# Second attention: POOL asks for the expert rows ahead of splitting the next queries and keys

## The chip, the cores and the metric

One core of a Trainium2 chip. The metric is the device time of one execution of the program, in microseconds; three runs of the kernel before have a median of 2298.01 us (2296.57 to 2299.47). The engines are TensorE (PE), VectorE (DVE), ScalarE (ACT), GpSimd (POOL) and SyncE (SP), which here only issues DMAs.

## What is computed

Two layers over x of shape (16, 256, 128). Each layer is x + attention(norm(x)) + experts(norm(x)). The change lies in the second layer's attention, with relative positions, while the rows of that layer's experts are added to the same tiles:

```python
pe_k = rel_emb_k[dist]
pe_v = rel_emb_v[dist]
q = q / jnp.sqrt(jnp.asarray(hd, x.dtype))
score = jnp.einsum('bhqd,bhkd->bhqk', q, k) + jnp.einsum('bhqd,qkd->bhqk', q, pe_k)
attn = jax.nn.softmax(score, axis=-1)
ctx = jnp.einsum('bhqk,bhkd->bhqd', attn, v) + jnp.einsum('bhqk,qkd->bhqd', attn, pe_v)
...
x = x + _L1_attn_ref(xn, ...) + _L1_ffn_ref(xn, ...)
```

There are 16 heads of 8 columns; `dist` is the distance of two positions, clipped at 64. The experts (top 2 of 8) have been computed by a stage before; what is left for this stage is to fetch, for each token, the rows of its two experts, scale them by the gates and add them.

## The kernel before, in words

The stages run one after another: norm, dense experts and attention of the first layer, then norm, gates, tables and experts of the second, and last `attn1_stage`, which the change touches. It handles 32 tiles of 128 queries, two per batch element, one per step. Step s has i = s mod 4; `it` is the half of the element (0 in even steps, 1 in odd ones), `par` the parity of the element. The first four steps are written out, the other 28 are a loop of four steps, run seven times. Each step has eight slots `hp`, one per pair of heads. Each engine has its own instruction queue, in an order written out by hand, and semaphores tie the queues together.

In each slot TensorE computes key scores of this step (line 1214), relative scores of the next step (line 1205), and transposes of the probabilities (line 1224); in slots 2 to 7 also the values of the step before (lines 1241, 1253, 1261). ScalarE keeps the relative scores (line 1331) and takes exponentials (line 1336). VectorE adds scores and band (line 1398). SP sends the relative scores to memory in four quarters (line 1528, `send_band`) and fetches them back skewed (line 1537, `fetch_band`).

A second chain feeds the steps. In slot 6 of an odd step TensorE projects queries and keys of the element after the next (`project_qk`, line 906); ScalarE keeps them (lines 915 to 917); POOL splits them into three bf16 parts (`split_qk`: lines 928, 934, 928, 934, 928); SP sends the parts (`send_parts`, line 941) and in the next, even step stacks them in three fills (`fill`, lines 953 and 955, five DMAs each). SP's order in an even step is: fill 0, which first waits until the parts have been sent, send quarter 0 of the next step, fetch quarter 3 of this step, fill 1, send 1, fetch 0, fill 2, send 2, fetch 1, send 3, fetch 2. In slot 0 of the following odd step TensorE waits for all fifteen DMAs of the three fills before the relative scores of line 1205. In slot 7 of an even step it projects the values of the element (`project_v`, line 1198), from a copy of x that POOL made in the odd step before (`copy_x`, line 1491).

The third chain is the expert rows. For step s POOL copies the two indices per token (line 1496), does a tiny multiply (line 1499) and issues two indirect DMAs of 128 rows of 128 floats each (line 1501, `gather(s)`); ahead of this it waits until VectorE has combined step s-1, since there is only one buffer. VectorE adds the rows at the end of step s+2 (`combine`, line 1428), ahead of the next step's scores. POOL's order in a step before the change:

```python
def step(r, i):
    it, par = tile_of(i)
    if it == 1:
        copy_x(r * 2 + par + 1)
        split_qk(nc.gpsimd, pool, front, one, r * 2 + par + 2, stacked[1 - par], (r + 1 + par) * STACK)
    if tiles_behind(r, i) >= 2:
        gather(r * 4 + i - 2)
```

`tiles_behind` is i in the first four steps and 2 later, so steps 0 and 1 gather nothing. After the last step POOL runs `gather(30)` and `gather(31)`, and VectorE the picks, combines and divisions that are left.

Of the kernel before, what the change touches and what calls it, by code (L numbers as in the profile page):

```python
# [235 lines left out]
def bc(ap, axis, n):  # L236

    shape = list(ap.shape)
    shape.insert(axis, n)
    return ap.unsqueeze(axis).to_broadcast(shape)  # L240
# [639 lines left out]
STACK = 16 * PARTS * (2 + PARTS)  # L880
# [39 lines left out]
def split_qk(ops, eng, front, one, n, free, count):  # L920

    sm, prt, low = front.sm, front.prt, front.low
    eng.wait_ge(sm["qk_ready"], n + 1)
    eng.wait_ge(free, count)
    src = front.qkf
    for k in range(PARTS):

        ins = ops.tensor_tensor(prt[:, k, :, :], src[:, :, :], bc(one[:, :].to_broadcast([P, T]), 1, 3), ALU.mult)  # L928
        if k == PARTS - 1:
            ins.then_inc(sm["split"], 1)  # L930
        else:
            ins.then_inc(sm["pool_step"], 1)
            eng.wait_ge(sm["pool_step"], n * 4 + 2 * k + 1)
            ops.tensor_tensor(low[:, :, :], src[:, :, :], prt[:, k, :, :], ALU.subtract).then_inc(sm["pool_step"], 1)  # L934
            eng.wait_ge(sm["pool_step"], n * 4 + 2 * k + 2)
            src = low
# [178 lines left out]
def attn1_stage(nc, front, x_all, xnT_all, a, gates, slot_ids, ident, one, bias_q, bias_k, bias_v, rel_st, tabs, pick, fold, ones_row):  # L1115
# [7 lines left out]
    with Pool(nc) as m:  # L1123
# [28 lines left out]
        stacked = [sm["stacked0"], sm["stacked1"]]  # L1152
# [4 lines left out]
        def steps(eng, step):  # L1157

            for i in range(4):
                step(0, i)  # L1160
            with eng.Fori(1, B // 2) as r:
                for i in range(4):
                    step(r, i)

        def tile_of(i):

            i %= 4
            return i % 2, i // 2
# [10 lines left out]
        def tiles_behind(r, i):  # L1179

            return 2 if not isinstance(r, int) else i

        with nc.Block() as block:
# [302 lines left out]
            @block.gpsimd  # L1486
            def _(pool):
                def copy_x(n):

                    pool.wait_ge(sm["v_done"], n)  # L1490
                    nc.gpsimd.tensor_copy(xb[:, :], xnT_all[:, bass.ds(n * T, T)]).then_inc(sm["xb_ready"], 1)

                def gather(s):

                    pool.wait_ge(sm["combined"], s)
                    nc.gpsimd.tensor_copy(ids[:, :, :], slot_ids[:, :, bass.ds(s, 1)]).then_inc(sm["ids_ready"], 1)
                    pool.wait_ge(sm["ids_ready"], s + 1)

                    nc.gpsimd.tensor_tensor(pool_taker[:, :], one[:, :], one[:, :], ALU.mult)
                    for k in range(2):  # L1500
                        nc.gpsimd.indirect_dma_start(  # L1501
                            out=rows[:, k, :], out_offset=None, in_=a["eo"],
                            in_offset=bass.IndirectOffsetOnAxis(ap=ids[:, k, :], axis=0)).then_inc(sm["rows_in"], 16)

                def step(r, i):
                    it, par = tile_of(i)
                    if it == 1:

                        copy_x(r * 2 + par + 1)
                        split_qk(nc.gpsimd, pool, front, one, r * 2 + par + 2, stacked[1 - par], (r + 1 + par) * STACK)  # L1510
                    if tiles_behind(r, i) >= 2:
                        gather(r * 4 + i - 2)

                pool.wait_ge(sm["loaded"], 16 * 4)
                pool.wait_ge(sm["cleared"], 1)
                copy_x(0)
                steps(pool, step)
                gather(last - 1)
                gather(last)
# [158 lines left out]
```

## Time and profile before

| | us |
|---|---|
| median of 3 runs | 2298.01 |
| the profiled execution, its own time | 2297.36 |
| its span, first to last instruction | 2295.70 |
| mean granted TensorE clock over the span | 0.881 |

The profile is that of one execution. In the rows of timelines the columns are start and duration in us, engine, line, operation, output <- inputs and count; in brackets stands the idle time of the engine ahead of it and what ended that. "issue" is time in which the engine waited for nothing that the profile shows. PEclk is the granted TensorE clock as a share of full speed.

### The profile page before, as it was taken

How to read it: one execution, taken by the hardware profiler on the slowest of the kernel's cores; microseconds unless marked ns; L12 is line 12 of the kernel's file. 1: busy time of each engine (PE TensorE's matmuls, PEld its weight loads, DVE VectorE, ACT ScalarE, POOL GpSimd, SP SyncE). 2: the span in 40 equal slices, each digit the busy share in tenths (PEclk: the TensorE clock that was granted, in tenths of full speed). 3: DMA queues.
4: the chain of work that ended last, by engine and by line, in shares of the span. 5: the costliest groups of instructions: out<-in, count | busy, mean ns of one | idle time of the engine just before them, and what ended most of it. 6: DMA issues, size and time to landing. Idle time of an engine off the chain costs nothing. (4 is left out here: it accounts for less than half of the span.)

```text
span 2295.7 us, 41554 instructions
## 1 busy us (share of the span) xinstructions
PE 1827.4 (80%) x13308; PEld 1365.0 (59%) x13308; DVE 887.0 (39%) x2802; ACT 769.9 (34%) x2089; POOL 442.4 (19%) x621
## 2 busy tenths in 40 slices
PE   3799999999999999405999986676777777777775
PEld 3567777777777777303555545455555555555553
DVE  3323333333333333540222214354444444445452
ACT  1332222222222222101222226355545454545552
POOL 1001111111111111175000001222222222222222
PEclk9999999999999999556999997788778787878887
DMA  1009100000000000042222216666555555656563
GB/s 52 31 0 79 33 0 0 0 0 0 0 0 0 0 0 0 1 114 92 82 93 91 83 47 190 169 166 167 164 158 163 158 163 158 167 158 174 171 171 102
DMA packets 249060, 195.00 MB, mean 85 GB/s; under 512 B 81395, under 2 KB 237902, under 8 KB 248901
## 3 DMA queue, kind: packets, MB, share of 16 engines
q1 hardware_dynamic: 240070, 179.07, 30.0%
q0 software_dynamic: 5376, 12.44, 1.9%
q10 hardware_dynamic: 3456, 1.57, 0.3%
q8 instruction: 76, 1.25, 0.2%
q14 instruction: 82, 0.67, 0.1%
HBM read 113.56 MB, written 79.31 MB: 84 GB/s over the span
## 5 line engine op out<-in xcount | busy, mean ns | idle before, releaser
L1336 ACT ACTIVATE a1Pm<-a1Pm,a1nmx 128x256 f32<-128x256 f32 x512 | 254.3, 501 | 187.1 <-DVE a1nmx L1398 187.0
L1398 DVE CUSTOM_DVE_ANT_0 a1Pm<-a1ps_S,a1Sb 128x256 f32<-128x256 f32 x512 | 195.8, 420 | 226.2 <-issue 221.7
L587 DVE TENSOR_TENSOR a0MT<-a0ps_M,mask 128x384 f32<-128x384 f32 x256 | 142.8, 558 | 314.1 <-PE a0ps_M L500 314.1
L551 ACT ACTIVATE a0qk<-a0ps_qk 128x512 f32<-128x512 f32 x128 | 76.5, 597 | 427.1 <-PE a0ps_qk L476 427.1
L1331 ACT ACTIVATE a1Rt<-a1ps_R 128x384 f32<-128x384 f32 x264 | 128.9, 488 | 230.7 <-PE a1ps_R L1205 218.7
L846 DVE TENSOR_TENSOR f1hid<-f1ge,f1ps_b 128x512 f32<-128x512 f32 x96 | 66.0, 687 | 286.4 <-PE f1ps_b L788 270.4
L1224 PE MATMUL a1ps_T<-ident,a1Pm 128*128 128x128 f32 x1024 | 173.5, 297 | 0.2 <-ACT a1Pm L1336 0.2
L1273 PE MATMUL a1ps_c<-a1w_out,a1cT 128*128 128x128 f32 x64 | 18.9, 387 | 188.1 <-DVE a1cT L1413 188.1
L584 DVE TENSOR_TENSOR a0AT<-a0ps_A,mask 128x384 f32<-128x384 f32 x256 | 130.9, 553 | 65.7 <-PE a0ps_A L485 65.7
L498 PE MATMUL a0ps_M<-a0AT 128*128 128x256 f32 x512 | 153.6, 382 | 0.0
L476 PE MATMUL a0ps_qk<-xnT_all,a0w_qk 128*128 (+1 forms) x512 | 145.1, 406 | 2.5 <-POOL a0w_qk L453 2.5
L453 POOL TENSOR_TENSOR a0w_v<-a0w_in,one 128x128 f32<-128x128 f32 x128 | 51.3, 401 | 435.5 <-PE a0ps_v L492 435.5
L796 PE MATMUL f1ps_o<-f1wo,f1hid 128*128 128x128 f32 (+1 forms) x768 | 117.6, 301 | 19.7 <-DVE f1hid L846 17.9
L1224 PEld LDWEIGHTS a1ps_T<-ident,a1Pm 128*128 128x128 f32 x1024 | 128.1, 155 | 2.8 <-ACT a1Pm L1336 0.5
L1205 PE MATMUL a1ps_R<-rel_st,a1stk 72*128 72x192 bf16 x528 | 97.1, 270 | 39.8 <-ACT a1Rt L1331 15.7
L1273 PEld LDWEIGHTS a1ps_c<-a1w_out,a1cT 128*128 128x128 f32 x64 | 12.9, 252 | 192.8 <-DVE a1cT L1413 192.8
L1214 PE MATMUL a1ps_S<-a1stk 72*128 72x256 bf16 x512 | 110.3, 301 | 20.1 <-issue 20.1
L1241 PE MATMUL a1ps_X<-a1PT,tabs 128*128 128x256 f32 x384 | 123.3, 470 | 0.0
L796 PEld LDWEIGHTS f1ps_o<-f1wo,f1hid 128*128 128x128 f32 (+1 forms) x768 | 100.1, 198 | 38.5 <-DVE f1hid L846 18.9
L499 PEld LDWEIGHTS a0ps_M<-a0AT 128*128 128x128 f32 x512 | 97.6, 191 | 13.3
L787 PE MATMUL f1ps_a<-f1xT,f1w 128*128 128x512 f32 x192 | 103.4, 621 | 0.7 <-issue 0.7
L476 PEld LDWEIGHTS a0ps_qk<-xnT_all,a0w_qk 128*128 128x128 f32 x512 | 87.8, 191 | 23.2 <-issue 2.9
(248 smaller groups left out, 3455.2 us busy)
## 6 DMA issues: line engine op xcount, KB each, us to landing
skew<-a1Rt SPq DMA_DIRECT2D x132, 384.0 KB, 3.8
a1Sb<-skew SPq DMA_DIRECT2D x131, 384.0 KB, 4.2
a1stk<-parts SPq DMA_DIRECT2D x102, 192.0 KB
f1w<-in_L_ffn_w_kernel SPq DMA_DIRECT2D x32, 344.0 KB
parts<-a1prt SPq DMA_DIRECT2D x18, 576.0 KB
a1stk<-parts SPq DMA_DIRECT2D x153, 64.0 KB
f1wo<-in_L_ffn_wo_kernel SPq DMA_DIRECT2D x16, 320.0 KB
slots<-zeros SPq DMA_DIRECT2D x8, 512.0 KB, 15.2
```

The lines of the kernel that those rows point to most:

```text
L476: ins = nc.tensor.matmul(ps_qk[:, i, :], w_qk[:, i, :], xnT_all[:, bass.ds(b * T, T)], start=True, stop=True)
L498: nc.tensor.matmul(ps_M[h][:, 0:T], AT[h][:, 0:P], AT[h][:, 0:T], start=True, stop=True)
L584: nc.vector.tensor_tensor(AT[h][:, :], ps_A[h][:, 0:HB], mask[:, :], ALU.mult).then_inc(A_ready, 1)
L587: nc.vector.tensor_tensor(MT[h][:, :], ps_M[h][:, 0:HB], mask[:, :], ALU.mult).then_inc(M_ready, 1)
L787: nc.tensor.matmul(ps_a[u % 2][0:n, :], w0[i][:, u * P:u * P + n], xT[i][:, :], start=True, stop=True).then_inc(a_done, 1)
L796: ins = nc.tensor.matmul(ps_o[i][:, s, :], hid[0:n, c, s * P:(s + 1) * P], wo[i][0:n, c, :], start=(c == 0), stop=(c == HC - 1))
L1214: ins = nc.tensor.matmul(ps_S[hp % 2][:, n, :], stk[par][:, 0, h, it * P:(it + 1) * P], stk[par][:, 1 + it, h, :], start=True, stop=True)
L1224: ins = nc.tensor.transpose(ps_T[k % 2][:, n, jt, :], Pm[:, place(2 * k + n), jt * P:(jt + 1) * P], ident[:, :])
L1241: ins = nc.tensor.matmul(ps_X[k % 2][:, n, :, :], tabs[:, t, :], PT[it][:, jt, :, ig * GI:(ig + 1) * GI], start=(q == 0), stop=(q == len(u ...
L1331: nc.scalar.activation(Rt[:, hp, :, :], ps_R[:, :, :].rearrange("p n c -> p c n"), ACT.Copy).then_inc(sm["R_ready"], 1)
L1336: nc.scalar.activation(Pm[:, place(h), :], Pm[:, place(h), :], ACT.Exp, bias=nmx[it][:, h:h + 1], scale=-1.0, accum_out=den[it][:, h:h + 1 ...
L1398: nc.vector.tensor_tensor_reduce(out=Pm[:, place(h), :], in0=ps_S[hp % 2][:, n, :], in1=bias_of(it, hp, n), scale=-1.0, scalar=3.0e38, op0 ...
```

## The change

In POOL's step the split of the next queries and keys moves behind the gather. The copy of x stays first, and nothing else changes; the projection of the next queries and keys stays in slot 6 of TensorE's odd step.

```diff
@@ -1507,9 +1507,11 @@
                     if it == 1:
 
                         copy_x(r * 2 + par + 1)
-                        split_qk(nc.gpsimd, pool, front, one, r * 2 + par + 2, stacked[1 - par], (r + 1 + par) * STACK)
                     if tiles_behind(r, i) >= 2:
                         gather(r * 4 + i - 2)
+                    if it == 1:
+
+                        split_qk(nc.gpsimd, pool, front, one, r * 2 + par + 2, stacked[1 - par], (r + 1 + par) * STACK)
```

## Rows read from the trace of the kernel before

**Rows 1.** The page, engines over the whole span: busy us, share, instructions.

```profile
PE 1827.4 (80%) x13308; PEld 1365.0 (59%) x13308; DVE 887.0 (39%) x2802; ACT 769.9 (34%) x2089; POOL 442.4 (19%) x621
```

**Rows 2.** Waits, 1330 to 2250 us: engine, line, releaser, us in total, times, longest.

```profile
DVE x_all L1428 <- DMA a1rows<-eo,a1ids: 178.7, 14, 13.2
...
PE a1ps_R L1205 <- DMA a1stk<-parts: 13.5, 4, 7.6
```

**Rows 3.** Timeline of POOL at the end of one odd step.

```profile
1697.69 1.47 POOL L928 TENSOR_TENSOR a1prt<-a1qkf,one 128x768 bf16<-128x768 f32 x1 [20.09 <-ACT a1qkf L917]
...
1704.21 1.47 POOL L928 TENSOR_TENSOR a1prt<-a1low,one 128x768 bf16<-128x768 f32 x1
1705.62 0.19 POOL L1496 COPY a1ids<-slot_ids 128x2 uint32 x1
...
1707.55 0.96 POOL L1501 DMA_INDIRECT a1rows<-eo,a1ids  x1 [0.30 <-issue]
```

**Rows 4.** Timeline of VectorE, the same place.

```profile
1710.30 0.35 DVE L1428 SCALAR_TENSOR_TENSOR x_all<-a1rows,gates,x_all 128x128 f32 x1 [12.38 <-DMA a1rows<-eo,a1ids]
...
1715.34 0.06 DVE L1395 MEMSET a1taker<- 1x1 f32 x1 [4.18 <-issue]
```

**Rows 5.** Timeline of TensorE: first, second and last of 16 projections (line 906).

```profile
1424.90 1.10 PE L906 MATMUL a1ps_p<-xnT_all,a1w_in 128*128 128x256 f32 x4 [0.47 <-issue]
...
1477.01 1.10 PE L906 MATMUL a1ps_p<-xnT_all,a1w_in 128*128 128x256 f32 x4 [0.47 <-issue]
...
2251.46 1.13 PE L906 MATMUL a1ps_p<-xnT_all,a1w_in 128*128 x4 [0.39 <-DVE a1X L1407]
```

**Rows 6.** Timelines, pair from 1424.90: VectorE in slot 6, TensorE in slot 0.

```profile
1447.57 0.42 DVE L1398 CUSTOM_DVE_ANT_0 a1Pm<-a1ps_S,a1Sb 128x256 f32<-128x256 f32 x1 [5.97 <-issue]
...
1457.64 0.50 PE L1205 MATMUL a1ps_R<-rel_st,a1stk 72*128 72x192 bf16 x2 [4.67 <-DMA a1stk<-parts]
```

**Rows 7.** Windows: stretch, us, busy us (instructions) by engine, PEclk, DMA share, GB/s.

```profile
1424.90:1435.30 10.40, 10.23 (x94) 8.17 (x95) 6.53 (x32) 9.44 (x32) 7.66 (x6) 1.00 0.26 78
...
1448.00:1457.60 9.60, 4.80 (x44) 3.44 (x44) 4.89 (x26) 2.97 (x11) 0.40 (x1) 0.50 0.96 230
...
1457.64:1477.01 19.37, 18.90 (x148) 14.96 (x148) 9.84 (x40) 11.81 (x40) 0.00 (x0) 0.75 0.55 163
...
1735.30:1753.37 18.07, 16.77 (x149) 12.48 (x147) 11.45 (x54) 11.80 (x39) 0.40 (x1) 0.91 0.57 169
2015.40:2031.79 16.39, 15.10 (x149) 11.26 (x147) 11.36 (x54) 11.67 (x39) 0.40 (x1) 1.00 0.63 185
```

**Rows 8.** Timelines, first pair: SP's band sends and first fill, TensorE in slot 0.

```profile
1379.56 4.76 SPq L1528 DMA_DIRECT2D skew<-a1Rt  x4
...
1386.19 0.92 SPq L953 DMA_DIRECT2D a1stk<-parts  x2
...
1409.17 0.50 PE L1205 MATMUL a1ps_R<-rel_st,a1stk 72*128 72x192 bf16 x2 [7.59 <-DMA a1stk<-parts]
```

**Rows 9.** Timelines, pair from 1424.90: POOL's split and next copy, VectorE's combine.

```profile
1433.87 1.47 POOL L928 TENSOR_TENSOR a1prt<-a1low,one 128x768 bf16<-128x768 f32 x1
...
1450.17 0.73 DVE L1428 SCALAR_TENSOR_TENSOR x_all<-a1rows,gates,x_all 128x128 f32<-128x128 f32 x2
...
1452.61 0.40 POOL L1491 COPY a1xb<-xnT_all 128x256 f32<-128x256 f32 x1 [14.34 <-PE a1ps_p L1198]
```

**Rows 10.** Timeline of SP, the same pair: the first fill's start.

```profile
1438.17 0.78 SPq L953 DMA_DIRECT2D a1stk<-parts  x2
```

**Rows 11.** Timelines of the tail: POOL's last split, VectorE's last combines and picks.

```profile
2260.52 1.47 POOL L928 TENSOR_TENSOR a1prt<-a1low,one 128x768 bf16<-128x768 f32 x1
...
2266.51 0.35 DVE L1428 SCALAR_TENSOR_TENSOR x_all<-a1rows,gates,x_all 128x128 f32 x1 [12.28 <-DMA a1rows<-eo,a1ids]
...
2276.87 0.69 DVE L1407 TENSOR_TENSOR a1X<-a1ps_p,pick 128x512 f32<-128x512 f32 x1 [0.36 <-PE a1ps_p L1241]
...
2283.48 0.74 DVE L1428 SCALAR_TENSOR_TENSOR x_all<-a1rows,gates,x_all 128x128 f32<-128x128 f32 x2
```

## The prediction

> **What bounds the kernel now.** I read first the page's engine shares: TensorE's matmuls fill 80% of the span [rows 1], which says little about the stage that the change touches. So I went to the waits of that stage, the second attention with its 32 tile steps. There VectorE waits 14 times in line 1428 for the expert rows, 178.7 us in all and about 12.8 us each [rows 2]. A fifteenth wait, in the last step, comes up under the tail. One wait in each odd step: that is the pattern to explain, and the timelines of POOL and VectorE do it. POOL sits idle for 20.09 us until ScalarE has the next queries and keys, splits them in five instructions, and only then starts the gather (1705.62), whose rows land for VectorE at 1710.30 after 12.38 us of waiting [rows 3, 4]. The rows that VectorE waits for could have been asked for 20 us earlier; they stand behind the split in POOL's queue. Undoing that is what the diff does.
>
> How far this helps depends on the loop that is closed next. A pair of steps (odd, then even) has a chain of its own: project the next queries and keys in slot 6 of the odd step, keep, split, send the parts, stack them in three fills during the even step, and only then may TensorE start slot 0 of the next odd step, whose slot 6 projects again. From the second projection (1477.01) to the sixteenth (2251.46) lie 14 such pairs and 774.45 us, 55.3 us each [rows 5].
>
> **One pair of this very trace has no gather wait**: the one from 1424.90 to 1477.01, whose odd step has no rows to add yet. It took 52.11 us [rows 5]. The time that VectorE did not wait was waited elsewhere: VectorE stood 5.97 us in slot 6 (the row puts it down to issue; what it waits for there is the band's last quarter, whose fetch stands in SP's queue behind the first fill, and that waits for the split); then TensorE waited 4.67 us for the stacked operands [rows 6]. While that happened the DMA engines were 0.96 busy [rows 7]. Two later pairs, too, already have a wait for the stack, 1.2 us together (13.5 less 4.67 and the first pair's 7.59) [rows 2, 6, 8], with the gather wait still there. So the wait removed is largely parallel to a transfer chain that is nearly as long.
>
> **The change part by part.** It moves, in each odd step, the gather of POOL (copy of the ids, a small multiply, two indirect DMAs) ahead of the split's five instructions. Nothing is added or removed, SP's queue keeps its order and TensorE's slot 6 keeps its projection.
>
> The gather itself, moved: from the copy to the last issue's end about 2.9 us of POOL (1705.62 to 1708.51) [rows 3]. They go into the 20.09 us in which POOL idles before the split, so they cost nothing; with that cover gone they would delay the split by 2.9 us. The moved gather waits for the combine of the step before. In the pair without a wait that combine (1450.17, 0.73 us) ended before POOL's next copy of x (1452.61, which waits for the values' projection) [rows 9], so the gather can start at once, and the split queued behind it is not held. Its rows then land well before the combine at the step's end: slot 0 to slot 6 alone take 16 us or more [rows 7], a gather 4.7 (below).
>
> The gather's transfers, moved: two of 64 KB, now in the last fill's landing instead of after the split. At that stretch's 230 GB/s [rows 7] 128 KB take 0.57 us; the bounds are 0 (it fits in gaps) and 0.57 us, and I take 0.3.
>
> The new pair, worked out. Projection to the split's end: 1424.90 to 1435.34, 10.4 us [rows 5, 9]. Split's end to the first fill's issue: 1435.34 to 1438.17, 2.8 us [rows 9, 10]. First fill to the release of TensorE: 1438.17 to 1457.64, 19.5 us [rows 6, 10], and 0.3 for the gather: 19.8. Slot 0 of the odd step to its slot 6: this depends on TensorE's granted clock, which has fallen in the wait before it. Steps of today took 16.39 us at a granted clock of 1.00 (four of them, 16.39 to 16.41), 18.07 at 0.91 (eight, 18.06 to 18.17), and the one after the wait for the stack 19.37 at 0.75 [rows 7]. The lower end is 16.4 (no loss of clock). The upper end scales today's loop step to 0.75: the loss from 1.00 to 0.91 is 1.68 us, 25/9 of it is 4.7, so 21.1. I take 19.0, near the 19.37, since its preceding wait is the one that the change would make every time. Sum: 10.4 + 2.8 + 19.8 + 19.0 = 52.0 us a pair. For 14 pairs that is 728.0 against 774.45, a gain of 46.5 us.
>
> At the loop's end VectorE also idles 4.18 us (charged to issue) at the start of an even step [rows 4]. I cost it at nothing: VectorE has 5.97 us of waiting in slot 6 of that step [rows 6], and this covers it. Without that cover it would cost 4.2 us in each second pair, 7 × 4.2 = 29 us.
>
> The tail, after the last projection: the 12.28 us wait goes [rows 11], but gather 30 stays behind the split, which ends at 2261.99. A gather takes 4.7 us from copy to landing (1705.62 to 1710.30) [rows 3, 4], so its rows come at 2266.7, after the last pick (2277.56 less 12.28, 2265.3). Its combine ends at 2267.4, gather 31 lands about 4.9 later, and the last combine ends at 2273.0 instead of 2284.2 [rows 11]: a gain of 11 us. What is late there next is that pair of gathers in a row.
>
> Together 57.5 us. Against the profiled execution's 2297.36 us (span 2295.70 and 1.66 around it) this gives 2239.9; the median of the runs stands 0.65 above that execution, so 2240.5 us.
>
> **One rule against it.** The split used to run while VectorE stood still; now VectorE works beside it. In the pair without a wait it did so already: VectorE was busy 6.53 of 10.40 us, and a split instruction took 1.47 us, the same 1.47 as beside an idle VectorE [rows 3, 7, 9]. The Trainium skill, GPSIMD Engine Reference, section Specifications, says that POOL and VectorE share their SBUF interfaces and contend where VectorE reads two SBUF inputs or runs in a two-port mode. By that rule the split would stretch and the chain with it; by the row it does not, and the sum keeps 10.4.
>
> **The rivals.** First, the whole wait is won: the stack is never late, and 178.7 + 12.28 us go, less 1.3 in the tail. Time: 2297.36 - 189.7 + 0.65 = 2108 us. For it speaks the wait table, where it is the longest wait of VectorE for a transfer [rows 2]; against it that the pair without the wait took 52.11 us, with TensorE waiting on the stack [rows 5, 6]. Chance 0.05.
>
> Second, slower: the three fills take longer, because the even step now runs ahead and its band transfers fall into the same burst. Price: the very first pair, with four sends of the band issued close ahead of it, needed 1386.19 to 1409.17, 22.98 us, for the three fills [rows 8]. With 0.57 for the gather and a late clock (20.2 us, between 19.37 and 21.1) a pair is 10.4 + 2.8 + 23.55 + 20.2 = 56.95, 14 of them 797.3, 22.9 more than now, less 11 in the tail: 2310 us. It decides once a pair passes 56.4 us (785.5 / 14 = 56.1 is break-even with the tail, plus 4.6 / 14). Against it: the burst of the first pair came from a standing start. Chance 0.05.
>
> Third, POOL is slowed by VectorE: if the split stood still in VectorE's busy share, 6.53 / 10.40 of 8.0 us (1697.69 to 1705.68) [rows 3], it would be 5.0 us longer, a pair 57.0, and the time 2240.5 + 70 = 2310 us. The equal durations speak against it. It is what the rule of the Trainium skill's GPSIMD Engine Reference, section Specifications, would do here. Chance 0.01.
>
> Fourth, the change does not do what it says: the early gather still comes late, held by the combine that it waits for, and the time stays at 2298. The order of combine and copy in the pair without a wait [rows 9] speaks against it. Chance 0.02.
>
> **How the numbers follow.** The forecast case has 0.87. Its own ends: 10.4 + 2.8 + 19.5 + 16.4 = 49.1 a pair gives 2200 us, and 10.4 + 2.8 + 20.1 + 21.1 = 54.4 gives 2274. The range cuts both ends a little, since their terms would have to err together: 49.7 to 54.0 a pair, 2208 to 2268 us. About 0.2% (4.6 us) is what a measurement of this kernel can tell from no change. Faster: 0.87 + 0.05 = 0.92; same: 0.02; slower: 0.05 + 0.01 = 0.06.
>
> **What would show it.** Right: VectorE's wait in line 1428 all but gone; TensorE's wait for the stacked operands in line 1205 up from 13.5 us to some 60 us over 14 pairs; a wait of VectorE of some 6 us in slot 6 of each even step, for the band's last quarter; projections 50 to 54 us apart. The first pair, 52.11, unchanged. Wrong: no wait for the stack and a pair under 48 us (the fills were not the limit), fills longer than 21 us, a split instruction longer than 1.5 us, or a gather that starts late in the odd step.

## The result, and the profile after

The changed kernel takes 2246.95 us (median of 10 runs, 2233.78 to 2257.27) against 2299.95 us of the kernel before (10 runs): a ratio of 0.9768, with an interval of 0.9743 to 0.9794. The forecast was 2240.5 us, in a range of 2208 to 2268.

| | before | after |
|---|---|---|
| the profiled execution, us | 2297.36 | 2251.69 |
| its span, us | 2295.70 | 2250.10 |
| first projection (line 906), us from the span's start | 1424.90 | 1430.28 |
| second projection | 1477.01 | 1481.67 |
| sixteenth projection | 2251.46 | 2214.24 |
| the 14 pairs between, us each | 55.32 | 52.33 |
| sixteenth projection to the end of the last combine | 32.76 | 24.30 |

So the 45.7 us between the two executions are 41.9 us of the 14 pairs and 8.5 us of the tail, less 4.7 us by which the changed kernel's second projection came later. Those 4.7 us are not the change's: the first projection came 5.4 us later already, ahead of the first step in which the order on POOL matters.

The waits of the stage (1330 to 2250 us: engine, line, releaser, us in total, times, longest) answer to [rows 2]. The 178.7 us of line 1428 are gone from the list; what stands there now:

```profile
PE a1ps_R L1205 <- DMA a1stk<-parts: 94.5, 16, 7.6
DVE a1taker L1395 <- DMA a1Sb<-skew: 64.3, 22, 9.2
...
PE a1ps_c L1273 <- DVE a1cT L1413: 21.4, 12, 2.6
```

TensorE waits for the stacked operands in line 1205, once in each pair, 94.5 us where it was 13.5. VectorE waits for band transfers. Most of the wait was not won, it changed its place. POOL's timeline in one odd step, which answers to [rows 3], shows the order turned round:

```profile
1769.03 0.18 POOL L1496 COPY a1ids<-slot_ids 128x2 uint32 x1
...
1771.03 0.96 POOL L1501 DMA_INDIRECT a1rows<-eo,a1ids  x1 [0.30 <-issue]
1794.75 1.47 POOL L928 TENSOR_TENSOR a1prt<-a1qkf,one 128x768 bf16<-128x768 f32 x1 [22.76 <-ACT a1qkf L917]
1796.29 1.64 POOL L934 TENSOR_TENSOR a1low<-a1qkf,a1prt 128x768 f32<-128x768 f32 x1
...
1801.28 1.47 POOL L928 TENSOR_TENSOR a1prt<-a1low,one 128x768 bf16<-128x768 f32 x1
```

The gather starts at 1769.03, 23 us before the projection, in a stretch in which POOL has nothing else to do. VectorE's timeline of the same pair answers to [rows 4, 6]:

```profile
1765.29 0.06 DVE L1395 MEMSET a1taker<- 1x1 f32 x1 [3.10 <-DMA a1Sb<-skew]
...
1794.90 1.47 DVE L1428 SCALAR_TENSOR_TENSOR x_all<-a1rows,gates,x_all 128x128 f32 x1
1796.51 1.56 DVE L1428 SCALAR_TENSOR_TENSOR x_all<-a1rows,gates,x_all 128x128 f32 x1
...
1801.82 1.01 DVE L1436 COPY a1rrep<-a1rden 128x128 f32<-128x128 f32 x1
```

The combine waits for nothing now, but it takes 1.47 and 1.56 us where it took 0.35; the last section comes back to this. The first row is the wait for the band's last quarter in the even step's slot 6. SP's and TensorE's timelines follow the chain of the same pair, and answer to [rows 5, 6, 10]:

```profile
1751.00 0.34 SPq L941 DMA_DIRECT2D parts<-a1prt  x1
1755.08 0.78 SPq L953 DMA_DIRECT2D a1stk<-parts  x2
...
1766.64 2.15 SPq L955 DMA_DIRECT2D a1stk<-parts  x3
```

```profile
1774.02 0.50 PE L1205 MATMUL a1ps_R<-rel_st,a1stk 72*128 72x192 bf16 x2 [5.30 <-DMA a1stk<-parts]
...
1792.21 1.13 PE L906 MATMUL a1ps_p<-xnT_all,a1w_in 128*128 x4 [0.39 <-DVE a1X L1407]
```

From the sending of the parts to the release of TensorE pass 23 us; the issue of the fills' last DMA ends at 1768.79, and TensorE is released 5.2 us later. The windows (stretch, us, busy us by engine, PEclk, DMA share, GB/s) answer to [rows 7]:

```profile
1774.02:1792.21 18.19, 17.80 (x147) 14.04 (x148) 9.64 (x40) 11.67 (x39) 0.00 (x0) 0.80 0.60 181
...
1672.14:1688.46 16.32, 15.94 (x147) 12.62 (x148) 9.63 (x40) 11.64 (x39) 0.00 (x0) 0.90 0.62 189
1755.08:1774.02 18.94, 11.69 (x151) 8.40 (x151) 10.30 (x45) 8.01 (x27) 2.67 (x5) 0.92 0.87 219
```

The DMA engines are 0.87 busy from the first fill to the release. The first two rows are odd steps, from slot 0 to slot 6: at a granted clock of 0.80 one takes 18.19 us, at 0.90 one takes 16.32.

### The profile page after: what moved, and what is told of

Read it like the earlier page. It is cut to its first block and busy times, and to the rows that moved or that the text cites. A ratio compares the mean times of both kernels' runs of the same rounds, so it can differ in the third digit from the quotient of the medians.

```text
span 2250.1 us, 41554 instructions
## 1 busy us (share of the span) xinstructions
PE 1860.0 (83%) x13308; PEld 1393.5 (62%) x13308; DVE 936.9 (42%) x2802; ACT 771.2 (34%) x2089; POOL 441.7 (20%) x621
## 3 DMA queue, kind: packets, MB, share of 16 engines
q10 hardware_dynamic: 3456, 1.57, 0.3%
## 5 line engine op out<-in xcount | busy, mean ns | idle before, releaser
L1205 PE MATMUL a1ps_R<-rel_st,a1stk 72*128 72x192 bf16 x528 | 103.6, 285 | 133.0 <-DMA a1stk<-parts 94.5
L1224 PE MATMUL a1ps_T<-ident,a1Pm 128*128 128x128 f32 x1024 | 189.8, 317 | 0.2 <-ACT a1Pm L1336 0.2
L1205 PEld LDWEIGHTS a1ps_R<-rel_st,a1stk 72*128 72x128 bf16 x528 | 53.4, 110 | 161.0 <-issue 94.7
L1224 PEld LDWEIGHTS a1ps_T<-ident,a1Pm 128*128 128x128 f32 x1024 | 141.2, 167 | 3.1 <-ACT a1Pm L1336 0.5
L1214 PE MATMUL a1ps_S<-a1stk 72*128 72x256 bf16 x512 | 115.3, 312 | 19.4 <-issue 19.4
L484 PE MATMUL a0ps_A<-a0qk 64*128 64x256 f32 x512 | 91.3, 430 | 11.0 <-ACT a0qk L551 11.0
```

Of the source, the lines that this page charges most:

```text
L1205: ins = nc.tensor.matmul(ps_R[:, n, :], stk[par][:, 0, 2 * hp + n, it * P:(it + 1) * P], rel_st[:, it, :], start=True, stop=True)
L1214: ins = nc.tensor.matmul(ps_S[hp % 2][:, n, :], stk[par][:, 0, h, it * P:(it + 1) * P], stk[par][:, 1 + it, h, :], start=True, stop=True)
L1224: ins = nc.tensor.transpose(ps_T[k % 2][:, n, jt, :], Pm[:, place(2 * k + n), jt * P:(jt + 1) * P], ident[:, :])
```

## The experiments

The theory: projection, split, sending of the parts, the three fills, slot 0 and slot 6 form one closed loop, and what the change wins is only the part of the gather wait that this loop does not take back. The rivals: the engines' own work or the queues' order sets the pace (1), the order on POOL has a value of its own (2), the wait in slot 6 is on the path (3).

To compare them, the chain of each pair is cut in four, with times from the timelines of TensorE, POOL and SP: **a**, from the projection's start to the end of the split's third multiply; **b**, from there to the first fill's issue; **c**, from there to TensorE's first relative scores of the next odd step; **d**, from there to the next projection. Means over the 14 pairs from the second projection on, in us:

| kernel | a | b | c | d | pair | median, us | ratio to before |
|---|---|---|---|---|---|---|---|
| before | 10.56 | 2.81 | 24.69 | 17.26 | 55.32 | 2299.95 | 1 |
| changed | 10.57 | 3.39 | 19.92 | 18.44 | 52.33 | 2246.95 | 0.9768 |
| changed, 2 more POOL multiplies | 13.43 | 2.94 | 20.09 | 18.32 | 54.79 | 2287.06 | 0.9957 (0.9932 to 0.9982) |
| changed, thin fills | 10.56 | 3.18 | 13.53 | 16.18 | 43.46 | 2127.54 | 0.9275 (0.9255 to 0.9295) |
| before, thin fills | 10.55 | 2.81 | 23.08 | 16.41 | 52.86 | 2265.17 | 0.9868 (0.9845 to 0.9890) |
| changed, band first | 10.56 | 3.37 | 20.37 | 18.35 | 52.65 | 2253.98 | 0.9807 (0.9762 to 0.9852) |
| changed, band before parts | 10.57 | 5.36 | 17.22 | 18.85 | 51.99 | 2239.05 | 0.9738 (0.9702 to 0.9774) |
| changed, projection in slot 1 | 11.33 | 12.13 | 20.20 | 3.75 | 47.41 | 2155.95 | 0.9371 (0.9325 to 0.9418) |
| before, projection in slot 1 | 11.19 | 12.65 | 19.74 | 3.73 | 47.32 | 2166.79 | 0.9413 (0.9366 to 0.9460) |
| the same as two above, parts sent earlier | 11.15 | 7.11 | 21.76 | 3.44 | 43.45 | 2107.78 | 0.9179 (0.9156 to 0.9202) |

Where the projection stands in slot 1, d runs from slot 0 to slot 1.

### A longer split

```diff
+        pad = m.sb("a1pad", [P, 2, 3, T], BF16)
...
+                        pool.wait_ge(sm["qk_ready"], r * 2 + par + 3)
+                        for k in range(2):
+                            nc.gpsimd.tensor_tensor(pad[:, k, :, :], front.qkf[:, :, :], bc(one[:, :].to_broadcast([P, T]), 1, 3), ALU.mult)
                         split_qk(nc.gpsimd, pool, front, one, r * 2 + par + 2, stacked[1 - par], (r + 1 + par) * STACK)
```

> The changed kernel with two more POOL multiplies of 1.47 us ahead of each split, whose output nothing reads. Loop theory: the chain is longer by 3.0 us in each pair, so 14 x 3.0 = 42 us or so slower than the changed kernel, near 2290 us. Rival 1 (slack in the chain ahead of the fills): the same time as the changed kernel within 10 us.

Measured: 2287.06 us, 40 us slower than the changed kernel. POOL's timeline, with the two multiplies in one row:

```profile
1809.15 2.94 POOL L1517 TENSOR_TENSOR a1pad<-a1qkf,one 128x768 bf16<-128x768 f32 x2 [23.00 <-ACT a1qkf L917]
1812.05 1.51 POOL L928 TENSOR_TENSOR a1prt<-a1qkf,one 128x768 bf16<-128x768 f32 x1
```

Term a grew by 2.86 us and the pair by 2.46. An engine that is busy for 20% of the changed kernel's span sets the pace here, nearly us for us. Rival 1 falls for this part of the chain.

### Thin fills, in both kernels

```diff
-            sp.dma_start(stk[par][rows, w, :, :], k_rows[:, w, :, :]).then_inc(front.stacked[par], 16)
+            sp.dma_start(stk[par][rows, w, hs, :], k_rows[:, w, hs, :]).then_inc(front.stacked[par], 16)
...
-                            stack(sp, front, parts, r * 2 + par + 1, 1 - par, (c,))
+                            stack(sp, front, parts, r * 2 + par + 1, 1 - par, (c,), slice(0, H1 if isinstance(r, int) else 2))
```

> The changed kernel with the three fills carrying 2 of 16 heads in the loop (the other heads' operands stay those of the first elements; the number of DMAs and of semaphore steps is the same). Loop theory: first fill to release of TensorE falls from 19.9 to some 11 us, the wait for the stack goes, a pair takes 42 to 45 us, and the time is 2120 to 2150 us: without the fills the whole gather wait would have been won. Rival (bytes of the fills do not matter, their queue's order does): a pair over 49 us, above 2205 us.

> The kernel before with the same thin fills. Loop theory: nothing waits for the fills there, so it stays within 1% of the kernel before, 2275 to 2315 us, with VectorE's wait of 12 us a pair in line 1428 as it was; against the changed kernel with thin fills the order on POOL is then worth some 150 us. Rival (the fills also set the pace of the kernel before): faster by 3% or more, below 2230 us.

Both kernels leave 14 of 16 heads out of the fills in the loop and compute something else by it; only their times are of use.

Measured: 2127.54 us and 2265.17 us. The waits of the kernel before with thin fills (1330 to 2250 us):

```profile
DVE x_all L1428 <- DMA a1rows<-eo,a1ids: 185.6, 15, 12.6
...
PE a1ps_R L1205 <- DMA a1stk<-parts: 11.4, 2, 7.0
```

and of the changed kernel with thin fills, whose list has no wait of line 1428 for rows:

```profile
PE a1ps_R L1205 <- DMA a1stk<-parts: 18.3, 12, 7.1
```

In the kernel before, thin fills leave the wait of line 1428 where it was, and the two long waits for the stack are those of the first elements, whose fills are whole. With thin fills the same move on POOL is worth 138 us (2265.17 less 2127.54), with whole fills 53. So some three quarters of the gather wait could be won, 9.4 of 12.4 us a pair (52.86 less 43.46; 185.6 / 15), and the whole fills take most of that back. The rival falls, by which the bytes of the fills do not matter: 43.46 us a pair, not over 49. The size of c was missed, 13.53 us where some 11 were expected; of the 18.3 us that TensorE still waits for the stack, 6.6 lie in the 14 pairs. The second expectation missed by a little, too: 1.3% faster than before instead of within 1%. Term d, at 16.41 us, is 0.85 us under that of the kernel before, and c 1.6.

### The band out of the fills' way

```diff
-                    fill(0)
                     send_band(s + 1, nit, 0)
                     fetch_band(s, it, 3)
+                    fill(0)
                     fill(1)
```

> The changed kernel with SP's send of quarter 0 and fetch of quarter 3 put ahead of the first fill in each step, so that they no longer stand behind the wait for the parts. Loop theory: VectorE's wait in slot 6 of even steps goes, and the pair stays set by the stack; it gains only what the fills gain from two band transfers out of their way: 0.9 us of SP's issue (13 us in all) if issuing limits the fills, up to 3.3 us (46 us in all) if bytes do. Rival 3 (the wait in slot 6 is on the path): a pair shorter by 5 to 6 us, 70 us or more in all.

Measured: 2253.98 us, no gain, where 13 to 46 us were expected. VectorE's wait in slot 6 did go, as in this row of one pair; it is 0.40 us in all 14 pairs:

```profile
1761.65 0.42 DVE L1398 CUSTOM_DVE_ANT_0 a1Pm<-a1ps_S,a1Sb 128x256 f32<-128x256 f32 x1 [0.40 <-issue]
```

The pair did not get shorter by it, 52.65 us against 52.33, while TensorE's wait for the stack grew from 5.8 to 7.5 us a pair. So rival 3 falls here already. What did not come is the gain in the fills: b stayed at 3.37 us and c at 20.37. The two band DMAs still stood behind the sending of the parts, which is the last entry of the odd step and waits for the split. In the next run the parts are sent in the even step, behind the two:

```diff
                     send_band(s + 1, nit, 0)
                     fetch_band(s, it, 3)
+                    if it == 0:
+                        send_parts(sp, front, parts, r * 2 + par + 1)
+                    fill(0)
                     fill(1)
...
-                    if it == 1:
-                        send_parts(sp, front, parts, r * 2 + par + 2)
...
-                send_parts(sp, front, parts, 1)
...
+                send_parts(sp, front, parts, B + 1)
```

> In the run with the band first, its two DMAs still stood behind the sending of the parts, which waits for the split. Here the parts are sent in the even step, behind send of quarter 0 and fetch of quarter 3. Loop theory: VectorE's wait for the band in slot 6 of even steps all but goes, TensorE's wait for the stack grows by as much, and a pair gains only what 0.77 MB less in the stretch from the parts to the stack give, 0 to 3.3 us of 52.3: 2200 to 2250 us. Rival 3 (the wait in slot 6 is on the path): a pair shorter by 5 to 6 us, 2180 us or less.

Measured: 2239.05 us, inside what the loop theory had; against the changed kernel's 2246.95 the intervals of the two ratios overlap. VectorE's and TensorE's timelines in one pair:

```profile
1764.06 0.42 DVE L1398 CUSTOM_DVE_ANT_0 a1Pm<-a1ps_S,a1Sb 128x256 f32<-128x256 f32 x1 [0.40 <-issue]
```

```profile
1774.90 0.50 PE L1205 MATMUL a1ps_R<-rel_st,a1stk 72*128 72x192 bf16 x2 [6.91 <-DMA a1stk<-parts]
```

Slot 6 of the even step has no wait left but 0.40 us, in all 14 pairs. TensorE waits for the stack 109.5 us in all instead of 94.5, but most of this growth lies in the two waits ahead of the 14 pairs; in the 14 it is 6.2 us a pair instead of 5.8. The pair is 0.3 us shorter. Rival 3 falls a second time: the wait in slot 6 lay beside the path. That c fell by 2.7 us while b rose by 2.0 suggests where the two band transfers went: beside the sending of the parts.

### The projection earlier

```diff
-                        if it == 1 and hp == 6:
+                        if it == 1 and hp == 1:
                             project_qk(r * 2 + par + 2)
...
-                        if it == 1 and hp == 6:
+                        if it == 1 and hp == 1:
                             keep_qk(nc, act, front, ps_p, bias_q, bias_k, r * 2 + par + 2)
```

(with the waits that go with it: the projection no longer needs this element's picks, and the values of slot 3, which write the same accumulator, wait for ScalarE's keeping of it)

> The changed kernel with the projection of the next queries and keys moved from slot 6 of the odd step to slot 1 (and ScalarE's keeping with it). Loop theory (projection, split, send, three fills, slot 0, slot 6 form one closed loop of 52 us): the split is over in mid step and the parts are sent right after SP's last fetch of the step, some 3.6 us after the old projection instead of 10.4 after it, so a pair takes 45 to 46 us, and the time is near 2150 us. Rival 1 (the fills' transfers or the engines' own work set the pace, and the chain ahead of them has slack): a pair stays at 50 us or more, above 2215 us.

> The kernel before (split ahead of the gather) with the projection in slot 1. Loop theory: an early split no longer holds the gather, so the order of the two on POOL stops to matter: within 1% of the run with gather first, no wait of VectorE in line 1428 over 1 us. Rival 2 (the order on POOL has a value of its own): slower than the run with gather first by 40 us or more.

Measured: 2155.95 us with the gather first, 2166.79 with the split first. A pair takes 47.41 and 47.32 us; in neither list is there a wait of line 1428 for rows. The loop gives way where the theory has it. Its pair came out 1.4 us above the 45 to 46 expected, since the parts, ready early, wait 6.8 us for their turn in SP's queue and then take 5.3 us. The order on POOL has no value of its own in the pair: rival 2 falls, as the two intervals overlap. This is the shortest way to put the cause: the gather was late because the split ahead of it waited for slot 6.

Last, the parts are sent ahead of the odd step's last three band DMAs, in the kernel with the gather first:

```diff
+                    if it == 1:
+                        send_parts(sp, front, parts, r * 2 + par + 2)
                     fetch_band(s + 1, nit, 1)
                     send_band(s + 1, nit, 3)
                     fetch_band(s + 1, nit, 2)
-                    if it == 1:
-                        send_parts(sp, front, parts, r * 2 + par + 2)
```

> The kernel with the projection in slot 1, and besides this SP sends the parts ahead of its last three band DMAs of the odd step. In the run with the projection in slot 1 alone the parts were ready 6.8 us before SP sent them and took 5.3 us more until the first fill. Loop theory: up to 5 us less per pair of 47.4, so 42 to 45 us a pair and 2085 to 2125 us. Rival (now the engines' own work sets the pace): within 1% of the run with the projection in slot 1 alone.

Measured: 2107.78 us, 8.2% under the kernel before and some 6% under the changed one, the fastest of all; the rival, a time within 1% of the run with the projection in slot 1 alone, falls. A pair takes 43.45 us, as long as with thin fills (43.46). The wait for the stack is still 50.4 us in the list, so the loop is not quite out of the way; that the engines' own work sets the pace next was not tried.

## Why the prediction was right, and which steps missed

**The mechanism was right.** The wait of line 1428 went, and the stack became the limit; the pair without a gather wait was the right preview. The runs show each link of it: the split's length counts (a longer split), the fills hold most of the rest of the gain back (thin fills), and a projection that comes earlier frees it.

**The pair**: 52.0 us forecast, 52.33 measured, term by term 10.4, 2.8, 19.8, 19.0 against 10.57, 3.39, 19.92, 18.44. That the sum comes so near is in part luck: an error of 0.6 us in the second term and one of 0.6 the other way in the last cancel. The term of 2.8 was mis-sized: with the 0.02 us before the sending it is 2.8 in six of the 14 pairs and 3.4 to 4.9 in the others, 4.08 from 1751.00 to 1755.08 in the one shown; what holds the parts up there was not tried. The term of 19.0 was taken a little too near the preview: in three of the 14 pairs it is 16.3 to 16.4 us at a granted clock of 0.89 to 0.90, in the others 18.2 to 19.4 at 0.75 to 0.80. The forecast read this term off the granted clock alone, and that is not enough: 0.90 goes with 16.32 us here and 0.91 went with 18.07 before [rows 7]. VectorE is busy 9.63 us in the one stretch and 11.45 in the other; whether that makes the difference was not tried.

That c fell from 24.69 to 19.92 is the gain itself. The kernel before, in the pair from 1695.15, SP and ScalarE:

```profile
1709.32 2.08 SPq L955 DMA_DIRECT2D a1stk<-parts  x3
1717.84 0.40 SPq L1528 DMA_DIRECT2D skew<-a1Rt  x1
```

```profile
1715.86 0.51 ACT L1336 ACTIVATE a1Pm<-a1Pm,a1nmx 128x256 f32<-128x256 f32 x1 [13.50 <-DVE a1nmx L1398]
...
1717.34 0.47 ACT L1331 ACTIVATE a1Rt<-a1ps_R 128x384 f32<-128x384 f32 x1
```

SP stood 6.4 us after the first fill, for relative scores that ScalarE had not kept yet. TensorE had made them at 1702.75, but their keeping (line 1331) stands in ScalarE's queue behind exponentials, and these waited 13.50 us for the scores of VectorE, which stood in line 1428 until 1710.30 and then idled the 4.18 us of the loop's end [rows 4]. So the late gather held up the fills. Of the wait of 12.8 us a pair, the change wins 4.8 in c and loses 1.2 in d and 0.6 in b.

**The wait for the stack**: "some 60 us" was said; 94.5 less the first two pairs' 7.6 and 5.4 is 81.5 us, 5.8 a pair. The wait in slot 6, for which some 6 us were said in each even step, missed: it is 2.0 to 3.3 us in nine of the 14 pairs, 3.10 in the one shown, and not above 0.40 in five. Why it is so much smaller was not tried; the 3.2 us by which VectorE's instructions stretch beside the split (the last section) come ahead of it in the queue. The first pair, said to stay at 52.11 us, took 51.39.

**The tail** is the term that missed: 11 us forecast, 8.5 measured. VectorE's timeline there answers to [rows 11]:

```profile
2216.92 1.47 DVE L1428 SCALAR_TENSOR_TENSOR x_all<-a1rows,gates,x_all 128x128 f32 x1
2218.54 1.57 DVE L1428 SCALAR_TENSOR_TENSOR x_all<-a1rows,gates,x_all 128x128 f32 x1 [0.15 <-DVE x_all L1428]
...
2220.50 1.09 DVE L1436 COPY a1rrep<-a1rden 128x128 f32<-128x128 f32 x1
...
2231.80 0.73 DVE L1428 SCALAR_TENSOR_TENSOR x_all<-a1rows,gates,x_all 128x128 f32<-128x128 f32 x2
...
2237.80 0.74 DVE L1428 SCALAR_TENSOR_TENSOR x_all<-a1rows,gates,x_all 128x128 f32<-128x128 f32 x2
```

The combine and the copy ran beside the split and took 3.2 us more than alone (1.47 and 1.57 instead of 0.35 each, 1.09 instead of 0.23). Counted from the projection, the first pick came 2.8 us later than in the kernel before less its 12.28 us of waiting (12.27 us against 9.49), which is about what the tail missed. The pair of late gathers, which the forecast had as the tail's limit, was not: neither of the two combines at 2231.80 and 2237.80 waited.

**The rule on the shared SBUF interfaces** was weighed on one side only. The step said that by the row the split does not stretch, and it did not: its multiplies still take 1.47 us. But VectorE pays. The Trainium skill, GPSIMD Engine Reference, section Specifications, names exactly the case, VectorE with two SBUF inputs, and line 1428 has two; the trace agrees, 0.35 to 1.47 and 1.56 us. The preview pair had no combine beside its split, but it held a hint that the step overlooked, in the rows of POOL and VectorE there:

```profile
1428.87 1.65 POOL L934 TENSOR_TENSOR a1low<-a1qkf,a1prt 128x768 f32<-128x768 f32 x1
```

```profile
1430.20 0.40 DVE L1436 COPY a1rrep<-a1rden 128x128 f32<-128x128 f32 x1
```

VectorE's copy took 0.40 us where its median over the run is 0.23, and it ended 0.08 us after POOL's subtraction. The third rival, in which POOL is the one slowed, falls.

**The rest**: the loop's 4.18 us of VectorE cost nothing that the pair's terms show, as the forecast had it, but they did not stay whole either: at the start of six of the 14 even steps VectorE idled 3.7 to 4.2 us before and idles 1.8 to 3.0 now; the moved gather took nothing from the split, a being 10.57 against 10.56.

## What to carry to other kernels

Before a wait is priced at its length, look in the trace for a round in which it happens not to occur: that round's own time, and who waits in it, is the price. In-order queues couple chains that have nothing to do with each other; the cure with the greatest effect here was not to reorder behind the late step but to make the late step early (the projection in slot 1, the parts sent as soon as they are there). And the sum over a closed loop, term by term, told within 1% where the new period would settle, though with two errors of 0.6 us that cancelled.

## What the runs showed of the hardware

VectorE's instructions of lines 1428 and 1436 stretch when they run beside POOL's split, and POOL's do not: the split's multiplies take 1.47 us in every pair of both kernels. Line 1428 over the whole run (duration in ns min/median/max) in the changed kernel:

```profile
L1428 DVE SCALAR_TENSOR_TENSOR x_all<-a1rows,gates,x_all x64: 341/353/1683, 1455.9 to 2238.2; 128x128 f32 x56, 128x128 f32<-128x128 f32 x8
```

and in the one with the projection in slot 1, where the split runs in mid step:

```profile
L1428 DVE SCALAR_TENSOR_TENSOR x_all<-a1rows,gates,x_all x64: 342/350/353, 1444.3 to 2152.1; 128x128 f32 x56, 128x128 f32<-128x128 f32 x8
```

The rows of one pair in the first section show more: the combine at 1794.90 ends at 1796.37, just after POOL's multiply that began at 1794.75 ends (1796.22), and the second ends at 1798.07, just after POOL's subtraction (1797.93); the copy of line 1436 ends at 1802.83, POOL's third multiply at 1802.75. In these three places VectorE's instruction waits out the POOL instruction it meets, however short its own work is. Line 1428 has two inputs in SBUF, the copy of line 1436 only one; why the copy waits, too, no run here shows. Over the 14 pairs VectorE is busy 411.10 us instead of 364.08, while with the early projection and early parts it is 365.49:

```profile
1481.67:2214.24 732.57, 590.90 (x5405) 452.62 (x5405) 411.10 (x1624) 400.66 (x1303) 177.28 (x196) 0.83 0.62 172
```

```profile
1477.01:2251.46 774.45, 561.74 (x5404) 427.36 (x5405) 364.08 (x1624) 399.47 (x1303) 177.93 (x196) 0.82 0.59 163
```

```profile
1455.48:2063.84 608.36, 542.08 (x5406) 422.65 (x5405) 365.49 (x1624) 396.16 (x1306) 177.87 (x196) 0.90 0.77 208
```

(windows over the 14 pairs: the changed kernel, the kernel before, the one with early projection and early parts). In the changed kernel's pairs these 3.4 us a pair do not show in term a, in which they fall (10.57 us against 10.56); what they cost later in the pair was not tried.
